# Filling the diagonal of the attention exponentials on GpSimd in place of a matmul into the scores

## The diff under test

The tile `big_bf`, its making and the matmul of it into the scores (64 times) are gone. GpSimd instead writes the constant `PS`, the scaled exp(0.5 - 0.5), on the diagonal of the 128x128 blocks of `f_b` after the exponential, with two selects per diagonal unit; `split` of such a unit waits for them. In GpSimd's program the new `set_self` stands behind `first_half` of the next group, except for the first visit.

```diff
-            pool.wait_ge(const_made, 9)
-            ts(big_bf[:, :], ident_f[:, :], BIG, None, ALU.mult).then_inc(const_made, 1)
...
+            def set_self(v):
+
+                for u in range(UT * v, UT * v + UT):
+                    pool.wait_ge(exp_done, u + 1)
+                    for h in range(2):
+                        c = h * GW + (2 * (u % UT) + h) * P
+                        blk = f_b[:, u % NF, c:c + P]
+                        nc.gpsimd.affine_select(out=blk, in_=blk, compare_op=ALU.not_equal, fill=PS, base=0,
+                                                pattern=[[-1, P]], channel_multiplier=1).then_inc(self_set, 1)
+
             set_diagonal(0)
             first_half(0)
+            set_self(0)
             first_half(1)
             for i in range(1, NG):
                 set_diagonal(2 * i)
                 if i + 1 < NG:
                     first_half(i + 1)
+                set_self(2 * i)
...
+                gi, gj, t = groups(u)
                 dve.wait_ge(exp_done, u + 1)
+                if gi == gj:
+                    dve.wait_ge(self_set, UT * UT * gi + UT * (t + 1))
...
-            pe.wait_ge(const_made, 10)
+            pe.wait_ge(const_made, 9)
...
-                    if gi == gj:
-                        mm(o[:, c:c + P], ident_bf[:, :], big_bf[:, :], start=False, stop=False, skip_group_check=True)
```

More of the change, by code:

```diff
@@ L50, in gnn_kernel @@
     NLB = (NG - ON_POOL) * GB
-    BIG = 64.0 * HS * HS
     adj_rows = adj.rearrange("(b p) n -> p b n", p=P)
@@ L104, in gnn_kernel @@
         ident_f = sb("ident_f", [P, P], F32)
-        big_bf = sb("big_bf", [P, P], BF16)
         wt = sb("wt", [P, D], F32)
@@ L150, in gnn_kernel @@
             sem("scores_ready"), sem("tanh_done"), sem("exp_done"), sem("split_done"))
+        self_set = sem("self_set")
         adjt_ready, masked_i, masked_j, diag_set = sem("adjt_ready"), sem("masked_i"), sem("masked_j"), sem("diag_set")
```

## What the kernel has to compute

```python
Hn = (H - mean) * jax.lax.rsqrt(var + BN_EPS) * gamma + beta
Hx = Hn @ Wt + bt
e = jax.nn.sigmoid(Hx @ Hx.T)
mask = jnp.ceil(A * 0.01) > 0
Am = jnp.where(mask, e, NEG_FILL)
Am = Am.at[idx, idx].set(1.0)
Aw = jax.nn.softmax(Am, axis=1)
out1 = _leaky_relu(Hn @ W1 + b1)
out2 = _leaky_relu(Aw @ (Hn @ W2 + b2))
# result: layernorm(x + concatenate([out1, out2]))
```

## The kernel as it stood

| what | before |
|---|---|
| median of 3 runs | 1159.07 us (1158.8 to 1160.05) |
| the profiled execution's own time | 1160.11 us |
| span of its profile | 1158.3 us |
| PE busy | 1119.5 us (97%) |
| DVE busy | 1055.2 us (91%) |
| ACT busy | 920.5 us (79%) |
| POOL busy | 471.7 us (41%) |
| chain of work that ended last | PE 94%, issue 2%, DVE 2% |

### Profiler output for the unedited kernel

The page is one execution under the profiler, slowest core; times in us unless marked ns, Lnnn a source line. Parts: engine busy times, 40 slices in busy tenths (PEclk is TensorE's granted clock), DMA queues, the critical chain, the costliest instruction groups (busy, mean ns, idle before and its releaser), DMA issues.

```text
span 1158.3 us, 42011 instructions
## 1 busy us (share of the span) xinstructions
PE 1119.5 (97%) x18308; PEld 911.0 (79%) x18308; DVE 1055.2 (91%) x1051; ACT 920.5 (79%) x1345; POOL 471.7 (41%) x495
## 2 busy tenths in 40 slices
PE   5989999999999999999999999999999999999993
PEld 4667878777888888888888888888888888888882
DVE  4789999999998999998999899999898999999996
ACT  3668888888888888888888888888888888888881
POOL 1314444446400540071045027045081545485896
PEclk9999999999999999999999999999999999999997
DMA  9037777669888888888888888888888888888851
GB/s 296 2 117 247 247 242 241 224 223 314 274 251 262 252 270 256 256 258 262 259 254 268 254 256 265 259 253 269 253 261 262 261 262 261 262 262 259 267 180 38
DMA packets 147417, 279.74 MB, mean 242 GB/s; under 512 B 5473, under 2 KB 15329, under 8 KB 147233
## 3 DMA queue, kind: packets, MB, share of 16 engines
q1 hardware_dynamic: 145040, 273.43, 77.1%
q0 software_dynamic: 1040, 3.41, 0.8%
q10 hardware_dynamic: 1152, 0.20, 0.1%
HBM read 272.83 MB, written 4.19 MB: 239 GB/s over the span
## 4 chain that ended last, share of the span: by engine, by line
PE 94%; issue 2%; DVE 2%; ACT 0%; POOL 0%; ACTq 0%; DVEq 0%; POOLq 0%
PE pt_ps L629 19%; PE adj_t L596 10%; PE sc L576 10%; PE sc L575 10%; PE sc L579 10%; PE acc_j L603 6%; PE acc_j L604 6%; PE acc_j L602 6%; PE acc_i L603 5%; PE acc_i L604 5%; PE acc_i L602 5%; PE pt_ps L551 1%; PE acc_i L560 1%; PE acc_j L560 0%; DVE f_b L425 0%
## 5 line engine op out<-in xcount | busy, mean ns | idle before, releaser
L425 DVE TENSOR_TENSOR f_b<-f_b 128x1024 f16<-128x1024 f32 x272 | 391.4, 1439 | 0.0
L352 ACT COPY p_t<-pt_ps 128x512 f32<-128x512 f32 x480 | 257.6, 588 | 141.6 <-PE pt_ps L629 141.6
L338 ACT ACTIVATE f_b<-sc 128x512 f32<-128x512 f32 x544 | 325.0, 598 | 36.7 <-PE sc L579 17.8
L432 DVE SCALAR_TENSOR_TENSOR p_i<-adj_t,f_b 128x1024 f32<-128x1024 bf16 x272 | 330.6, 1215 | 11.7 <-DVE f_b L425 8.1
L343 ACT ACTIVATE f_b<-f_b,cols 128x1024 f32<-128x1024 f32 x272 | 313.7, 1153 | 8.9
L443 DVE SCALAR_TENSOR_TENSOR p_j<-ring,f_b 128x1024 f32<-128x1024 f32 x240 | 297.6, 1240 | 0.0
L629 PE MATMUL pt_ps<-ident_f,p_j 128*128 128x128 f32 x1920 | 256.5, 277 | 0.0
L274 POOL TENSOR_TENSOR rden<-acc_s,minus_one 128x4 f32<-128x4 f32 x13 | 14.7, 1133 | 488.6 <-DVE acc_s L459 478.3
L575 PE MATMUL sc<-xt 128*128 128x512 f16 x544 | 206.4, 379 | 1.2 <-DVE xt L398 1.2
L576 PE MATMUL sc<-xt 128*128 128x512 f16 x544 | 206.4, 379 | 0.0
L579 PE MATMUL sc<-xt 128*128 128x512 f16 x544 | 206.3, 379 | 0.0
(11 more groups left out here) (100 smaller groups left out, 1661.5 us busy)
## 6 DMA issues: line engine op xcount, KB each, us to landing
ring<-in_adj_dram SPq DMA_DIRECT2D x256, 1024.0 KB, 5.5
res<-in_x_dram SPq DMA_DIRECT2D x8, 512.0 KB, 7.4
out_dram<-res POOLq DMA_DIRECT2D x13, 256.0 KB, 3.9
out_dram<-res SPq DMA_DIRECT2D x1, 768.0 KB, 4.1
wt<-in_L_gnn_Wt_dram ACTq DMA_DIRECT2D x1, 64.0 KB, 6.2
w<-in_L_gnn_W_dram ACTq DMA_DIRECT2D x2, 32.0 KB, 6.4
b<-in_L_gnn_b_dram ACTq DMA_DIRECT2D x2, 32.0 KB, 6.0
cols<-in_L_gnn_gamma_dram ACTq DMA_DIRECT2D x1, 0.5 KB, 2.9
```

What stands on the lines that cost most here:

```text
L338: nc.scalar.activation(f_b[:, u % NF, h * GW:(h + 1) * GW], sc[(2 * u + h) % NSC][:, :], ACT.Tanh, scale=0.5 / (HS * HS)).then_inc(tanh_do ...
L425: tt(f.bitcast(F16)[:, 0::2], f, f.bitcast(BF16)[:, 1::2], ALU.subtract).then_inc(split_done, 1)
L432: stt(out=p_i[:, u % 2, :], in0=adj_t[:, :], scalar=0.0, in1=f_b[:, u % NF, :], op0=ALU.is_gt, op1=ALU.mult).then_inc(masked_i, 1)
```

## Forecast, written ahead of the run

TensorE was taken to bound the first 270 us, VectorE close behind. Twelve pairs lose 2.4 us net, other diagonal visits return 0.7, and part may hide: plus 1.4, so 1160.5 us, 8 in 10 between 1155.6 and 1164.5.

## Measured

About level: a run takes 0.25% more time than it did.

| what | before | after |
|---|---|---|
| median of 11 runs each, taken side by side | 1159.85 us | 1162.47 us |
| ratio, 95% interval | 1 | 1.0025 [1.0017, 1.0033] |
| the profiled execution's own time | 1160.11 us | 1162.46 us |
| span of its profile | 1158.3 us | 1160.7 us |
| first flush of `acc_j` (a pair of visits is from one to the next) | 89.38 us | 88.20 us |

The changed kernel is slower by 2.6 us; the predicted 1160.5 us was in the right direction, and the measured time lies inside the range. The ratio, 0.25% over the kernel before, falls on the side to which the prediction gave 0.31, though its interval reaches down to 0.17%; "within 0.2%", the likeliest at 0.42, did not come. Of all runs one is left out, an execution of 2947.41 us of the kernel with both matmul and selects.

What follows compares the result with a forecast made beforehand.

Steps and rivals of the forecast that it cites:

- The removed matmul is short, 0.05 us a step, and the gain alone gives about 1155.8 us: On TensorE in the first 270 us, 64 removed matmuls save 3.2 to 3.4 us, giving about 1155.8 us by themselves.
- GpSimd leaves the second addition of `first_half` too late, and the split begins 1.0 us later: First diagonal unit of a pair: addition ends at 210.97, two selects take about 0.6, split starts about 211.65, not 210.63.
- A delay of 0.8 us of the mask behind the split, against 0.4 of slack, stalls TensorE by 0.4 us: At TensorE's transposes: slack 0.58 us less 0.2 for four removed matmuls; about 0.8 delay stalls TensorE about 0.4 per pair.
- Twelve pairs lose 0.2 us each, 2.4 together: In twelve pairs of visits of the shape shown, TensorE stalls 0.4 us against 0.2 gained, 2.4 us lost in all.
- Other diagonal visits give back 0.7 us: In the other diagonal visits, where GpSimd is done early, the change gives back about 0.7 us.
- Part of the delay may hide: The stalls may shift the stages against each other so that part of the delay hides; no size was given.
- The way to clearly slower, in which selects and splits hold each other up on the path: GpSimd's selects and VectorE's splits slow each other, another 0.3 us per pair, 1164 us; slower by over 0.2% had 0.31.

## Review

### Why the prediction was right

The main cause of the 2.6 us: the split of the first diagonal unit of a pair must wait for GpSimd, which is still in `first_half` (its part of `out1`) when the exponential is ready. A pair is one diagonal visit and one other, counted from one flush of `acc_j` to the next. The wait costs 6.7 us over the 13 pairs (178.13 us against 171.46 with neither matmul nor selects), and the removed matmuls give back only 3.0 of it there (174.49 to 171.46). With the selects put ahead of that work in GpSimd's program, and nothing else in the program changed, the kernel took 1156.15 us against 1160.26 before, so the wait and not the selects is what cost.

Point by point:

- *The removed matmul is short, 0.05 us a step, and the gain alone gives about 1155.8 us*: right. With the matmul and everything in its place left out the kernel took 1156.27 us, 4.0 us less than before; 3.2 to 3.4 were predicted. Of the 4.0, 3.0 stand in the pairs; the rest is the earlier start that is told below.
- *GpSimd leaves the second addition of `first_half` too late, and the split begins 1.0 us later*: right. It began 1.27 us after the start of the flush ahead of it, where it had been 0.33, so 0.94 later. That it would run shorter with GpSimd quiet held too, 1.36 us in place of 1.60.
- *A delay of 0.8 us of the mask behind the split, against 0.4 of slack, stalls TensorE by 0.4 us; VectorE's idle time of 0.56 us is less than the delay too*: the mechanism was right and the stall a little larger. The mask behind the split ended 3.74 us after the flush began, against 3.02 in the kernel with neither matmul nor selects, a delay of 0.72; TensorE had 0.36 us of slack in that kernel. That leaves 0.36, but TensorE's transposes began 0.14 us after the mask had ended. This handover was left out of the sum: 0.72 - 0.36 + 0.14 = 0.50. VectorE's idle time in the pair went from 0.56 to 0.86 us, up by the 0.30 that the pair lost.
- *Twelve pairs lose 0.2 us each, 2.4 together*: the mis-sized term. A pair went from 13.42 to 13.72 us: eleven of the thirteen lost about 0.30 each (0.26 to 0.37), the first and the last 0.17 and 0.16, together 3.64. The missing 0.1 us per pair is the handover of 0.14 from the point above, less the 0.04 by which the stall without it came out under the forecast.
- *Other diagonal visits give back 0.7 us*: the give-back did not come there. In the profiled executions 1.18 us were gained before the first pair, and 0.06 after the last. Of the 1.18, 0.97 stand in the trace before the first removed matmul could matter (scores start at 40.64 us in place of 41.61). That its size came near 0.7 is luck.
- *Part of the delay may hide*: the forecast took about 0.3 us off for this, without a row for it, and none hid. So the predicted 2.4 - 0.7 - 0.3 = 1.4 us stand against 3.64 - 1.24 = 2.40 between the spans; the forecast came as near as it did because the larger loss of the pairs was in part covered by a gain that it had not foreseen.
- That gain at the start seems to come with the change: in the three kernels without the matmul the scores start at 40.46 to 40.77 us, in the two with it at 41.45 and 41.61. If what the pairs gain or lose in the trace is taken from the medians, the three keep a gain of 1.0 to 1.2 us, and the kernel with both matmul and selects none. The granted TensorE clock from 28 to 40 us, as a share of the 2.4 GHz level, is 0.90 to 0.95 in the three and 0.84 and 0.87 in the two; each is a mean over a first part at 1.2 GHz (0.50 from 28 to 30 us in four of the five) and the rest at 2.4 GHz. How the change brings this about is open; no run was made for it.
- *The way to clearly slower, in which selects and splits hold each other up on the path*: not what happened. The selects that the split waited for took 0.54 us with VectorE idle, and that split 1.36. In the place where the selects run into VectorE's work most, behind the next unit's exponential, two of them took 1.61 us beside a split, but nothing waited for them.

One row of the trace invites a wrong reading: the row of waits named ScalarE's exponential for 10.3 us of the split's waiting, 12 times. The exponential of that unit had ended 2.5 us earlier; the one named was the next unit's, which happened to end just then. With GpSimd's program alone reordered, and ScalarE's left as it was, that wait fell from 0.86 to 0.16 us per pair.

Removing TensorE's work bought nothing as long as the wait stood. With the matmuls put back beside the selects a pair took 13.71 us, against 13.72 without them. In both, `mask_j`, the late addition, two selects, the split and its mask follow one another, and TensorE waits at their end with or without 0.2 us less to do.

### What to carry to other kernels

Work that moves to an idle engine takes its place in that engine's program; look at what stands ahead of it there, and at when that ends, before counting the idle share (GpSimd was 41% busy, and late). Where two engines are within a few per cent of each other, a wait on the second is compared with the slack at the next handover, with the handover's own time in the sum. When a wait has two semaphores, check that the instruction named as releaser is the one that the waiter needs.

### What the runs showed of the hardware

GpSimd's 128x256 addition took 0.73 us when it began beside `mask_i`, which reads one operand from PSUM, even where it ended beside `mask_j`; it took 1.60 us when it began beside `mask_j`, which reads both from SBUF. The `mask_j` that met the additions took 1.46 us in the pair shown, against 1.22 for the other one (215.42 us into the span). Two selects took 0.54 us with VectorE idle, and 1.61 us beside a split, both of whose operands are in SBUF. So it matters which VectorE instruction GpSimd meets. The late addition ran long in pair after pair (1.59 or 1.60 us in all twelve that start between 96 and 262 us).

The Trainium skill's page "SBUF — State Buffer", section "SBUF: two separate sides", says that VectorE and GpSimd share a port pair that is taken for a whole instruction, by VectorE among others when it has two SBUF inputs and GpSimd reads SBUF. The trace agrees with it, 0.73 against 1.60 us for the addition and 1.22 against 1.46 for `mask_j`.
